# In every fourth tile, x loaded in four transfers of 112, 6, 6 and 4 rows instead of one of 128

## What was changed

In the tiles with t % 4 == 2 (8 of 32) the load of x, 128 rows of 8 KB, is issued as four transfers one after another on the same ScalarE queue: rows 0 to 111, 112 to 117, 118 to 123 and 124 to 127. Each adds 16 to the semaphore of the buffer, and the count that the readers wait for is summed accordingly. All such tiles use buffer 0. Bytes, buffers and the place of the load in the program stay.

```diff
+        def x_slices(t):
+            return [(0, 112), (112, 118), (118, 124), (124, P)] if t % 4 == 2 else [(0, P)]
+
         def x_landings(t, buffer):
-            return (t - buffer) * 8 + 16
+            return 16 * sum(len(x_slices(k)) for k in range(buffer, t + 1, 2))
...
             def load_x(t, buffer):
-                act.dma_start(x_rows[:, buffer, :], x[bass.ds(t * P, P), :]).then_inc(x_landed[buffer], 16)
+                for first_row, end_row in x_slices(t):
+                    act.dma_start(x_rows[first_row:end_row, buffer, :],
+                                  x[t * P + first_row:t * P + end_row, :]).then_inc(x_landed[buffer], 16)
```

## The computation

```python
# feature_emb: (4096, 32, 64), W: (496, 64, 64)
idx_i, idx_j = PAIRS[:, 0], PAIRS[:, 1]        # combinations(range(32), 2)
v_i = feature_emb[:, idx_i, :]
v_j = feature_emb[:, idx_j, :]
proj = jnp.einsum('bpe,pfe->bpf', v_i, W)
return proj * v_j                              # (4096, 496, 64)
```

## Baseline

| | |
|---|---|
| time, median of 3 runs | 1334.84 us (1334.72 to 1335.29) |
| the profiled execution, its own time | 1334.19 us |
| its span, first to last instruction | 1332.4 us |
| busy: TensorE / VectorE / ScalarE | 1252.7 (94%) / 1182.0 (89%) / 77.6 us (6%) |
| DMA over the span | 562.59 MB, mean 422 GB/s |
| chain that ended last | DMA 46%, PE 41%, DVE 10%, issue 1% |
| of it by line | stores out<-stage 46%, PE L275 20%, PE L266 19%, DVE L313 10%, x loads 1% |
| TensorE clock granted, mean | 0.977 of full |

### Profiler output for the unedited kernel

One profiled execution on the slowest core, in us unless ns is written; L12 is line 12 of the kernel. 1 busy time (PEld: TensorE's weight loads), 2 busy tenths in 40 slices (PEclk: granted clock), 3 DMA queues, 4 the chain that ended last, 5 costly groups with the idle time before them and its releaser, 6 DMA issues.

```text
span 1332.4 us, 12814 instructions
## 1 busy us (share of the span) xinstructions
PE 1252.7 (94%) x5376; PEld 642.2 (48%) x5376; DVE 1182.0 (89%) x1504; ACT 77.6 (6%) x129; POOL 0.7 (0%) x6
## 2 busy tenths in 40 slices
PE   7999999999999999999999999999999999999992
PEld 3554544544545454445444454544455444554541
DVE  5999999988989989899898998989989899998992
ACT  0000000000000000000000000000000000000000
POOL 0000000000000000000000000000000000000000
PEclk9999999999999999999999999999999999999996
DMA  9999999999999999999999999999999999999997
GB/s 394 429 421 440 424 434 421 433 424 435 427 433 433 426 426 431 425 427 432 402 439 424 426 428 413 420 433 410 433 410 440 425 412 436 416 419 425 422 430 312
DMA packets 19786, 562.59 MB, mean 422 GB/s; under 512 B 2193, under 2 KB 2193, under 8 KB 2449
## 3 DMA queue, kind: packets, MB, share of 16 engines
q1 hardware_dynamic: 15120, 528.23, 92.5%
q10 hardware_dynamic: 4608, 33.56, 6.0%
HBM read 41.68 MB, written 520.09 MB: 422 GB/s over the span
## 4 chain that ended last, share of the span: by engine, by line
DMA 46%; PE 41%; DVE 10%; issue 1%; DVEq 0%; ACT 0%
DMA out<-stage 46%; PE slot L275 20%; PE slot L266 19%; DVE stage L313 10%; PE slot L235 1%; DMA x_rows<-x 1%; DVEq L310 0%; DVEq L130 0%; ACT x_turned L213 0%
## 5 line engine op out<-in xcount | busy, mean ns | idle before, releaser
L313 DVE TENSOR_TENSOR stage<-slot,x_rows 128x512 f32<-128x512 f32 (+15 forms) x1504 | 1182.0, 854 | 127.5 <-PE slot L266 78.6
L266 PE MATMUL slot<-w,x_turned 64*128 64x512 f32 (+7 forms) x2432 | 1023.0, 549 | 45.1 <-DVE stage L313 44.6
L275 PE MATMUL slot<-w,x_turned 64*128 64x512 f32 (+7 forms) x2432 | 980.4, 541 | 1.2
L275 PEld LDWEIGHTS slot<-w,x_turned 64*128 64x128 f32 x2432 | 413.2, 189 | 390.0 <-DVE stage L313 237.5
L266 PEld LDWEIGHTS slot<-w,x_turned 64*128 64x128 f32 x2432 | 388.7, 189 | 220.3 <-DVE stage L313 145.7
L213 ACT ACTIVATE x_turned<-slot 128x384 f32<-128x384 f32 (+1 forms) x128 | 76.4, 597 | 1217.4 <-PE slot L235 1217.4
L235 PE MATMUL slot<-identity,x_rows 128*128 128x128 f32 x512 | 84.3, 287 | 8.5 <-DMA x_rows<-x 8.5
L235 PEld LDWEIGHTS slot<-identity,x_rows 128*128 128x128 f32 x512 | 53.8, 141 | 54.3 <-issue 32.4
L213 ACT ACT_TABLE_LOAD x1 | 1.3, 1283 | 1.2 <-PEq L335 1.2
L202 POOL TENSOR_SCALAR_AFFINE_SELECT identity<-identity 128x128 f32<-128x128 f32 x1 | 0.3, 292 | 0.2 <-POOL identity L200 0.2
L200 POOL MEMSET identity<- 128x128 f32 x1 | 0.2, 204 | 0.3 <-POOLq L335 0.3
## 6 DMA issues: line engine op xcount, KB each, us to landing
out<-stage SPq DMA_DIRECT2D x62, 5472.0 KB, 25.5
out<-stage SPq DMA_DIRECT2D x31, 4928.0 KB, 24.8
x_rows<-x ACTq DMA_DIRECT2D x32, 1024.0 KB, 20.2
out<-stage SPq DMA_DIRECT2D x1, 3776.0 KB, 15.1
out<-stage SPq DMA_DIRECT2D x1, 2912.0 KB, 16.4
out<-stage SPq DMA_DIRECT2D x1, 2624.0 KB, 14.2
out<-stage SPq DMA_DIRECT2D x1, 2560.0 KB, 14.8
out<-stage SPq DMA_DIRECT2D x1, 2304.0 KB, 14.8
```

Source lines behind the costliest of these rows:

```text
L266: done = nc.tensor.matmul(lower_slot[:, col:col + cols], x_turned[0:EMBED, PLACE_OF_CHUNK[CHUNK_OF[i]], :], w[0:EMBED, wcol:wcol + cols], ...
L275: done = nc.tensor.matmul(upper_slot[:, col:col + cols], x_turned[EMBED:P, PLACE_OF_CHUNK[CHUNK_OF[i]], :], w[EMBED:P, wcol:wcol + cols], ...
L313: done = nc.vector.tensor_tensor(stage[:, a:a + n], slot[:, col:col + n], x_rows[:, buffer, j * EMBED:j * EMBED + n], MULT)
```

## Timing with the edit

New time over old: 1.0022, so close to no change.

The kernel takes 1337.59 us (1337.17 to 1338.10), against 1334.81 us (1334.50 to 1335.30) before: a ratio of 1.0022, 95% interval 1.0015 to 1.0028. It is 2.78 us slower, where 2.4 us less had been forecast.

A forecast was written before the change was run, and what follows sets the result against it. The prediction took the kernel to be bound by its stores, with lagging DMA engines relieved of 2.5 us over eight changed tiles, nearly all passing: 1334.84 - 2.4 = 1332.4 us, between 1329.8 and 1336.5.

The forecast's parts named there:

- The bound: Whole kernel: bound by its stores, the two hardware queues filling 98.5% of the DMA span; a store lands with its slowest engine.
- the 38.0 us that VectorE waited for stores: VectorE's 22 waits for a store to release its place; exceeding 2.5 us, they should let nearly all of it pass.
- The failed step: Eight changed tiles: lagging engines, taken to be among the ten or more with one row less, lose 2.5 us.
- the strongest way to the other side: Lagging engines get the small transfers: two rows more, 0.62 us in each of eight tiles, about 1339.8 us; slower overall 0.15.
- the drip at the end: Last store: traffic falls from 657 to 44 GB/s at 1323 us, dripping until about 1330 at share 0.10 of 16.
- the missing 1.5% of DMA time: DMA engines' span: taken as idle time of the non-lagging engines, more than the 0.4% extra work on the loaded ones.
- The size of a row: Load of x: one row costs an engine 0.31 us, from 6.0% of 1332.4 us over 32 x 8 rows.
- The issues: ScalarE's queue: three added issues don't count, since ScalarE is 6% busy and x lands after 20.2 us, half a tile.

## Review

### Why the prediction was wrong

**The main cause.** One of the 16 DMA engines is slower than the others and bounds the kernel, and the change gave it more work instead of less. It alone finishes the last store, 5.7 us behind the next before and 6.8 after. While the compute engines run, its store packets take 2.5% longer than the usual 1.618 us, and in the stretches of 30 us and more in which it could be followed they come without a gap, so what is added to it is added to the time. In each changed tile it now carries nine rows of x instead of eight, in three transfers instead of one. The trace shows the rows directly: followed by its longer packets, this engine carried nine rows in each of the five changed loads where its sequence could be followed, and eight in each of the 15 unchanged ones. One such row takes 0.31 us of it, so the ninth row alone makes 8 x 0.31 = 2.5 of the 2.78 us. Other splits of the same load moved the time with its rows. Below are all runs, by what the slow engine gets more in a changed tile; the sum is a fit with 0.24 us a row and 0.06 us a further transfer, times eight or 15 tiles; "seen" are its rows in the changed loads where it could be followed:

```
slices (tiles)            rows  transfers   sum, us   measured, us   rows seen (loads)
112,6,6,4 (8), change      +1       +2        +2.9       +2.78        9 (5)
the same, issued late      +1       +2        +2.9       +2.73        9 (4)
80,16,16,16 (8)             0       +3        +1.4       +1.44        8 (4)     fixes the transfer
112,4,4,4,4 (8)            -1        0        -1.9       -1.93        7 (4)     fixes the row
112,12,4 (8)                0       +1        +0.5       +0.50        8 (5), 6 (1)
112,5,5,6 (8)              +2       +3        +5.3       +5.35       10 (4)
112,6,6,4 (15)             +1       +2        +5.4       +4.99        9 (5), 7 (1)
```

"Issued late", as in all rows below the first, means after ScalarE's first copy of the tile. Two constants come from two of the runs, and the others follow within 0.5 us, from 1.93 us faster to 5.35 us slower. The two numbers seen once differ from the others in their run; following can slip to another engine where packets of several end together. How the 2.78 us divide is loose: by the fit 1.9 us are the row and about 1 us the transfers, by the row's 0.31 us of packet time it is 2.5 and 0.3. The measured differences have intervals of about 1 us (2 us in the last two runs) to either side and allow both.

**The bound.** That the kernel is bound by its stores, and that a store has landed only when its slowest engine is done, was right. With the load in 112 and four times four rows, TensorE's matrix and weight-load rows waited 7.2 and 9.1 us more for x than before, and the kernel was still 1.93 us faster, since the slow engine had eight rows less over the whole run. But the 38.0 us that VectorE waited for stores, by which the prediction let the gain pass, are no measure of it: with slices of 80, 16, 16 and 16 rows they rose to 53.9 us for 1.44 us more, with 112, 5, 5 and 6 to 42.2 us for 5.35 us more.

**The failed step: which engines the change relieves.** The prediction took it that the engines that lag are among the ten or more that lose a row, and counted 2.5 us off. Nothing in the trace of before said so; it rested on the number of engines, ten against six. The slow one is among the six. The prediction had named this as the strongest way to the other side, at two rows more and 1339.8 us, but it had left out the case between, one row more, which is the one that came. At its own price of a row that would have been 1334.8 + 2.5 = 1337.3 us, near the 1337.6 measured but outside its range, whose upper end was 1336.5. The 1339.8 us for two rows more lay outside the range as well, so the range didn't hold the way that the prediction itself called the strongest.

**The count of lagging engines.** It read the drip at the end, a share of 0.10 of 16, as one or two engines. The completions of the last store show one, 5.7 us behind the next. It took the missing 1.5% of DMA time for idle time of the other engines; part of it lies at the start and the end, for the DMA share was 1.00 from 90 to 412 us and 0.99 from 412 to 1231.

**The size of a row.** 0.31 us had been worked out from the share of packet time of the x queue, and it is what one row took on the slow engine, 0.31 us between two packets of stores, without overlap with them. A row taken from that engine in eight tiles gave 1.93 us and not 8 x 0.31 = 2.5, but the interval of that run, 0.7 to 3.1 us, holds both. So no run shows this term wrong.

**The issues.** The three added issues were left out of the sum since ScalarE is 6% busy. That was right for the time, though they weren't as short as one issue. Four took 4.74 us, one 0.37, and this made a copy 2.3 us late, but with the copy back in time the kernel took 1337.47 us, as slow as with the change. What had no term in the sum is a cost of the split itself: four transfers of 80, 16, 16 and 16 rows, which move no row between engines, cost 1.44 us. It doesn't go with the number of issues, since five transfers (112 and four times four) were faster than before; it fits a price on the slow engine for each transfer that reaches it.

**Which engine it is.** The Trainium skill, DMA: Bandwidth & Descriptors, section "Why a DMA increments its semaphore by 16 and not by 1", has a transfer use the largest number of engines up to 16 that divides its rows, the lowest-numbered ones. The packet counts agree on the number: 4736 = 4608 + 8 x (6 + 6 + 4). That the sets are nested, as lowest-numbered ones are, agrees with the runs: 5.35 us for the slices 112, 5, 5, 6 need the slow engine in all three small ones. The same page's "Latency and other measured facts" says that engines 7 and 15 are usually the slower ones, and ties its best guess at the cause to transfers issued from GpSimd. Here all loads and stores are issued from ScalarE and SyncE, and by the first rule neither 7 nor 15 is the slow one: they would have lost a row, and the time grew by 2.78 us. By the first rule the slow engine is the fifth, number 4; the records carry no engine numbers, so the number rests on the rule.

**What stays open.** Why this engine's packets are 2.5% longer. That they are as short as the others' within 2 us of VectorE's last instruction points to something that the running compute engines cause, but what it is, and whether the recording of their instructions has a part in it, no run shows; neither whether it is the same engine on every chip. Open too is what a further transfer costs: a closing packet is recorded with 9 ns, far less than 0.06 us, so it isn't the packet's own time.

### What to carry to other kernels

When the DMA engines are busy 98% of the time, as here, count bytes by engine and not in total, since a store lands with its slowest engine: moving one row of 8 KB per changed tile onto that engine cost more than relieving ten others could give. Look at the 16 completions of one store before shifting load; if a single one is always last, first find out which transfers reach it, by varying their row counts or by following its packets, and then take work off it (112 and four times four rows: 1.93 us less). Splitting has a price of its own (1.44 us for the split that moved no row, interval 0.3 to 2.7), so split only where the shift is worth more. Don't judge by the sum of VectorE's waits for stores: it was largest, 53.9 us, in a run that was 1.44 us slower, and 42.2 us in one that was 5.35 us slower.

### What the runs showed of the hardware

- One of 16 DMA engines was steadily slower: in the middle store of a tile it fell from 1.8 us behind the first at 135 us of the run to about 10.5 us, where the waits for the stores held it.
- Its store packets took 2.5% longer than the usual 1.618 us while the compute engines ran, and 1.618 us from 1311.3 us on, after VectorE's last instruction at 1309.5 us.
- A further transfer cost about 0.06 us beside its bytes, by the split that moved no row (24 of them on each engine, 1.44 us, interval 0.3 to 2.7).
- DMA issues one after another on ScalarE's queue aren't 0.37 us each: four took 2.7 to 4.7 us, also those of 16 rows and more (3.8 to 4.5 us).
